# Where a block's epilogue stands in VectorE's and ScalarE's order of tiles, in a graph layer bound by TensorE

**Profiler page.** The page is one execution under the profiler, slowest core; times in us unless marked ns, Lnnn a source line. Parts: engine busy times, 40 slices in busy tenths (PEclk is TensorE's granted clock), DMA queues, the critical chain, the costliest instruction groups (busy, mean ns, idle before and its releaser), DMA issues.

```text
span 924.4 us, 6368 instructions
## 1 busy us (share of the span) xinstructions
PE 913.8 (99%) x2458; PEld 433.6 (47%) x2458; DVE 850.4 (92%) x459; ACT 811.2 (88%) x340; POOL 186.8 (20%) x84
## 2 busy tenths in 40 slices
PE   8999999999999999999999999999999999999997
PEld 4554444444444444444444444444444444455545
DVE  6889999999999999999999899979999899997974
ACT  5989779989898999989799799997989889896981
POOL 0000000073000900046000640007300091001901
PEclk9999999999999999999999999999999999999999
DMA  9999978889887898878988789887988879887500
GB/s 343 404 425 430 374 300 344 333 302 340 308 320 284 311 330 325 296 276 335 333 296 319 282 316 330 318 288 281 338 325 302 319 283 332 317 306 278 199 23 25
DMA packets 40897, 281.73 MB, mean 305 GB/s; under 512 B 2976, under 2 KB 19616, under 8 KB 25376
## 3 DMA queue, kind: packets, MB, share of 16 engines
q1 hardware_dynamic: 32368, 276.77, 80.2%
q10 hardware_dynamic: 8496, 4.52, 1.6%
HBM read 277.09 MB, written 4.19 MB: 304 GB/s over the span
## 4 chain that ended last, share of the span: by engine, by line
PE 87%; SPq 4%; DVE 4%; DMA 2%; issue 2%; ACT 1%; POOL 0%; POOLq 0%; DVEq 0%
PE accT L827 74%; PE accT L836 10%; SPq L279 2%; DMA ring<-adj_tiles 2%; SPq L276 1%; DVE pair_mark L567 1%; PE turned L870 1%; PE last_acc L836 1%; DVE ring L518 1%; DVE ring L548 1%; DVE hid L513 1%; ACT ring L411 0%; ACT ring L415 0%; DVE marks L574 0%; PE turned L888 0%
## 5 line engine op out<-in xcount | busy, mean ns | idle before, releaser
L827 PE MATMUL accT<-ring,hid 128*128 128x512 f32 x1792 | 772.5, 592 | 2.1 <-ACT ring L415 1.3
L827 PEld LDWEIGHTS accT<-ring,hid 128*128 128x128 f32 x1792 | 339.0, 190 | 424.1 <-issue 420.7
L415 ACT ACTIVATE ring<-ring 128x4096 f32<-128x4096 f32 x121 | 434.0, 3615 | 4.9 <-DVE ring L518 2.3
L411 ACT ACTIVATE ring<-ring 128x4096 f32<-128x4096 f32 x83 | 299.7, 3611 | 71.5 <-DVE ring L548 68.8
L567 DVE SCALAR_TENSOR_TENSOR pair_mark<-ring 128x4096 bf16<-128x4096 f32 x60 | 265.2, 4419 | 27.3 <-issue 20.9
L518 DVE SCALAR_TENSOR_TENSOR ring<-ring 128x4096 f32<-128x4096 f32 (+2 forms) x58 | 187.0, 3242 | 8.3 <-DMA ring<-adj_tiles 7.9
L548 DVE TENSOR_SCALAR ring<-ring 128x4096 f32<-128x4096 f32 x83 | 187.2, 2285 | 2.5 <-DMA ring<-adj_tiles 2.5
L266 POOL TENSOR_TENSOR neg_mean<-moments,pool_const 128x8 f32<-128x8 f32 x7 | 15.1, 2155 | 691.8 <-DVE moments L615 691.8
L574 DVE TENSOR_TENSOR marks<-marks,pair_mark 128x4096 bf16<-128x4096 bf16 x60 | 137.5, 2292 | 2.0
L836 PE MATMUL accT<-ring,hid 128*128 128x512 f32 (+1 forms) x256 | 104.2, 540 | 0.0
L836 PEld LDWEIGHTS accT<-ring,hid 128*128 128x128 f32 x256 | 45.0, 191 | 35.5 <-issue 31.3
(11 more groups left out here) (66 smaller groups left out, 208.8 us busy)
## 6 DMA issues: line engine op xcount, KB each, us to landing
ring<-adj_tiles SPq DMA_DIRECT2D x121, 2048.0 KB, 7.7
ring<-adj_tiles SPq DMA_DIRECT2D x27, 512.0 KB, 13.5
x_sb<-x SPq DMA_DIRECT2D x8, 512.0 KB, 9.0
hid<-xT_tiles SPq DMA_DIRECT2D x15, 256.0 KB, 13.7
out<-norm_sb ACTq DMA_DIRECT2D x7, 512.0 KB, 8.8
ring<-adj_tiles SPq DMA_DIRECT2D x2, 256.0 KB, 3.8
hid<-xT_tiles ACTq DMA_DIRECT2D x1, 256.0 KB, 3.4
out<-norm_sb ACTq DMA_DIRECT2D x1, 256.0 KB, 2.3
```

The source lines that it names most:

```text
L411: nc.scalar.activation(ring[:, t % R, :, :], ring[:, t % R, :, :], ACT.Square).then_inc(act_squared, 1)
L415: nc.scalar.activation(ring[:, t % R, :, :], ring[:, t % R, :, :], ACT.Tanh).then_inc(filtered, 1)
L827: last = nc.tensor.matmul(accT[:, parity, a, :], hid[:, t, c * D:(c + 1) * D], ring[:, t % R, c, a * BANK:(a + 1) * BANK], start=(t == 0 a ...
```

**Old kernel.**

| what | before |
|---|---|
| median of 3 runs | 926.74 us (925.82 to 927.77) |
| the profiled execution | 926.27 us, span 924.4 us |
| PE busy | 913.8 us (99%) |
| DVE busy | 850.4 us (92%) |
| ACT busy | 811.2 us (88%) |
| POOL busy | 186.8 us (20%) |
| PE, 512-column passes of L827 | 772.5 us for 1792 |
| granted TensorE clock | 0.999 |
| epilogue on VectorE, one block | 1.22 (bias) + 1.23 (relu, x) + 1.65 (8 statistics) + 0.64 us (8 aggregates) |
| GpSimd, last block's statistics | 852.1 to 878.6 us |

**Computes.**

```python
def layer(h, adj, simlar, W_proj, b_proj, W_gcn, b_gcn):       # simlar is adj
    filt = jnp.tanh(adj * simlar) * (adj > 0)
    vals, idx = jax.lax.top_k(filt, 350)                       # 8192 x 8192, rows with few non-zeros
    ...
    h2 = jnp.tanh(h @ W_proj + b_proj)                         # 8192 x 128
    return jax.nn.relu(new_adj @ (h2 @ W_gcn) + b_gcn)
x = layernorm(x + layer(x, adj, adj, ...), axis=-1)            # mean and variance over 128
```

**Change tried.** The epilogue on VectorE is cut into two halves of four groups (a group is 128 rows), the first behind tile 8 and the second behind tile 10; all eight aggregates stand in the second. ScalarE scales four groups behind tile 13 and four behind tile 14, and issues the store behind the second. In the last block both halves of the scaling stand behind tile 15. The slow path for rows with many non-zeros keeps the old functions.

```diff
-        AT_EVACUATE, AT_PROJECT, AT_COUNT, AT_ADD, AT_NORM, AT_LOAD_X = 4, 5, 6, 9, 14, 2
+        AT_EVACUATE, AT_PROJECT, AT_COUNT, AT_ADD, AT_NORM, AT_LOAD_X = 4, 5, 6, (8, 10), (13, 14), 2
...
+            def normalise_first_half(e):
+                act.wait_ge(shift_ready, e + 1)
+                if e > 0:
+                    act.wait_ge(stored, 16 * e)
+                for k in range(TC):
+                    last = nc.scalar.activation(norm_sb[:, k, :], y_sb[:, k, :], ACT.Identity,
+                                                bias=shift[:, k:k + 1], scale=rstd[:, k:k + 1])
+                last.then_inc(half_normed, 1)
+
+            def normalise_second_half(e, target):
+                for k in range(TC, GROUPS):
+                    last = nc.scalar.activation(norm_sb[:, k, :], y_sb[:, k, :], ACT.Identity,
+                                                bias=shift[:, k:k + 1], scale=rstd[:, k:k + 1])
+                last.then_inc(normed, 1)
+                act.wait_ge(half_normed, e + 1)
+                act.wait_ge(normed, e + 1)
+                act.dma_start(target, norm_sb[:, :, :]).then_inc(stored, 16)
...
-                    if not first and t == (AT_NORM if b < NIB - 1 else NT - 1):
-                        normalise(b - 1, out_rows[b - 1], GROUPS)
+                    if not first and t == (AT_NORM[0] if b < NIB - 1 else NT - 1):
+                        normalise_first_half(b - 1)
+                    if not first and t == (AT_NORM[1] if b < NIB - 1 else NT - 1):
+                        normalise_second_half(b - 1, out_rows[b - 1])
...
+            def add_and_measure_first_half(e):
+
+                ys, xs = y_sb[:, 0:TC, :], x_sb[:, 0:TC, :]
+                dve.wait_ge(projected, e + 1)
+                if e > 0:
+                    dve.wait_ge(normed, e)
+                nc.vector.tensor_tensor(ys, turned[:, 0, :].rearrange("p (k d) -> p k d", d=D),
+                                        bias_g.unsqueeze(1).broadcast_to([P, TC, D]), ALU.add).then_inc(half_biased, 1)
+                dve.wait_ge(x_loaded, 16 * (e + 1))
+                dve.wait_ge(half_biased, 2 * e + 1)
+                nc.vector.scalar_tensor_tensor(out=ys, in0=ys, scalar=0.0, in1=xs, op0=ALU.max,
+                                               op1=ALU.add).then_inc(half_added, 1)
+                dve.wait_ge(half_added, e + 1)
+                for k in range(TC):
+                    last = nc.vector.bn_stats(bn[:, k, :], y_sb[:, k, :])
+                last.then_inc(half_measured, 1)
+
+            def add_and_measure_second_half(e):
+                ys, xs = y_sb[:, TC:GROUPS, :], x_sb[:, TC:GROUPS, :]
...
+                last.then_inc(measured, 1)
+                dve.wait_ge(half_measured, e + 1)
+                dve.wait_ge(measured, e + 1)
+                for k in range(GROUPS):
+                    last = nc.vector.bn_aggr(moments[:, k, :], bn[:, k, :])
+                last.then_inc(aggregated, 1)
...
-                    if t == AT_ADD:
-                        add_and_measure(b - 1, GROUPS, b)
+                    if t == AT_ADD[0]:
+                        add_and_measure_first_half(b - 1)
+                    if t == AT_ADD[1]:
+                        add_and_measure_second_half(b - 1)
```

**Forecast.** TensorE was taken to bound the kernel, with time added only where a tile comes later than it wants. 926.7 us plus 6.8 to 8.4 us, and a little for the middle, gave 934.8 us (range 931.0 to 940.0).

**Outcome.** The kernel now needs 0.8% more time.

| | before | changed |
|---|---|---|
| median | 926.31 us (4 runs, 925.82 to 927.77) | 933.88 us (4 runs, 933.11 to 935.51) |
| the profiled execution | 926.27 us, span 924.4 us | 935.51 us, span 933.7 us |
| spans of the other runs | | 931.3, 932.2, 931.9 us |
| PE / DVE / ACT busy | 913.8 / 850.4 / 811.2 us | 917.7 / 852.6 / 813.7 us |
| VectorE waited for the projection | 16.0 us in 4 of 7 epilogues | 19.3 us in all 7 (1.1 to 4.2 us each) |

The ratio is 1.008 (0.8% slower, 95% interval 1.0068 to 1.0092).

What follows compares the result with a forecast made beforehand.

Steps and rivals of the forecast that it cites:

- the old margin: Middle blocks before the change: ScalarE ends tile 15 at 673.8 us, TensorE wants it at 685.2.
- The forecast of where TensorE stalls: Last block, tile 15: ready at 902.0 us, wanted at 895.2, so a slack of 1.6 us becomes a 6.8 us stall.
- the old end of tile 15: Last block before the change: tile 15 ends on ScalarE at 854.2 + 11 x 3.6 = 893.6 us.
- The upper end, 8.4 us: Last block: the last marks and folds on VectorE come 8.4 us later; upper figure of the added time.
- "A little for the middle": Middle blocks: tile 15 ends at 684.5 us, wanted at 685.2; a stall of some tenths per block possible, none likely.
- "has to sit through those 9 us": VectorE behind tile 8 arrives a relu (2.3), mark (4.4) and add (2.3) earlier and waits that long for the projection.
- The strongest way to no loss: VectorE and ScalarE work up their lead before the last tiles; tile 15 in time, 926.5 us; within 0.2%: chance 0.10.

**Why the prediction was right.**

The forecast was 934.8 us (931.0 to 940.0), by a stall of 6.8 to 8.4 us in the last block and a little for the middle blocks; measured were 933.88 us. Its path in the last block was right. Its picture of how long VectorE waits was wrong, it put a term at the upper end that was not on the path, and the old margin that it read for the middle blocks holds for four of the six.

**The main cause.** VectorE's first half of the epilogue waits for the projection that TensorE makes behind tile 5. Put behind tile 8 instead of tile 9, this wait comes before the relu of tile 9, a mark and an add, 9 us of work that VectorE used to do ahead of it. They now follow the projection, while some 2.5 us of the epilogue have moved behind tile 10; so tile 10 reaches ScalarE 6.4 us later, and in the last block, where TensorE takes five tiles at 3.44 us each while ScalarE needs up to 7.2 us for one, tile 15 is ready 7.1 us after TensorE wants it. With that order in the last block alone the kernel took 933.39 us, against 926.47 us without it; with the halves behind tiles 9 and 10 in all blocks it took 927.00 us.

With the new order in all blocks but the last it still took 932.28 us: the order in the earlier blocks brings VectorE late into the last one, and the two causes overlap.

**The forecast of where TensorE stalls** was that in the last block the old slack of 1.6 us at tile 15 becomes a stall of 6.8 us. Measured: a wait of 3.27 us before tile 14, slow passes, a wait of 2.04 us before tile 15, in all 7.1 us at tile 15 and 7.3 us at the projection behind it. Less the 2.1 us by which this execution started late, tile 10 started at 860.6 us (forecast 860.5), the square of tile 12 ended at 876.7 (876.7), tile 15 ended at 902.3 (902.0). The missing 0.3 us is a wait of ScalarE for the relu of tile 14: VectorE is the later of the two for longer than the sum had it. A small slip stands in the sum for the old end of tile 15: eleven operations of 3.6 us from 854.2 come to 893.8, not 893.6, but the trace before has 893.6.

**The upper end, 8.4 us**, was for the case that VectorE's last marks and folds decide. They end 8.6 us later (913.9 - 2.1 against 903.2), but the chain of work that ended last runs from tile 15's products along TensorE, and the loss is 7.3 us. This term was not on the path. The point forecast of 934.8 us stands 8.1 us above its base of 926.7 us; the traces show 7.3 us and the medians 7.6 us. The 0.5 to 0.8 us too much are this term and the allowance for the middle together.

**"A little for the middle"** was also too much. The forecast had ScalarE end tile 15 of a middle block at 684.5 us, by the later epilogue, 26.5 us of GpSimd and the scaling, and TensorE want it at 685.2. Measured, with the 2.1 us taken off, were 684.7 and 685.3: a margin of 0.6 us. The other five middle blocks had 0.5 or 0.6 us too, and TensorE had no gap in any. It held, but by so little that the forecast could not have promised it. The old margin of over 11 us was read from one block; in blocks 1 and 2 it was 2.9 and 6.2 us, as VectorE came to their epilogues 8.6 and 5.4 us after the projection. There the change delayed tile 15 by only 2.4 and 5.7 us, since VectorE now comes to the wait in time in every block and the rest is counted from the projection. The forecast's new end of tile 15, added up from the projection, so held for all six; its old margin did not.

**That VectorE, standing behind tile 8, "has to sit through those 9 us"** of relu, mark and add was wrong as a picture of the changed kernel. In the last block it waits 4.2 us, less than the 5.0 us before, and in the others 1.1 to 4.2 us. From one projection to the next are 111.7 to 111.9 us, and VectorE is busy for 103.9 to 104.2 of them; a wait of 14 us in every block has no room. Only with the new order in the last block alone does it wait 14.9 us, once. With the new order in blocks 1 to 6 and the old one in the last, VectorE came to the last epilogue 5.6 us after the projection and TensorE stalled 3.5 us in the profiled execution, which took 930.09 us. The forecast time was not touched by this, since its sum starts from the projection, which ends the wait however long it is.

**The strongest way to no loss**, that VectorE and ScalarE work up their lead before the last tiles, was not seen: the lateness grows, from 6.4 us at tile 10 to 8.7 us at the end of tile 15, and behind the projection ScalarE waits for VectorE three times, 1.6, 1.7 and 0.3 us. The scaling in halves alone left the kernel at 926.06 us, so the shorter blocks it makes on ScalarE buy nothing.

The relu of tile 9 needed nothing of the projection, and yet started only after it and the first half of the epilogue, because it stands behind them in VectorE's list; VectorE stood idle for 4.2 us meanwhile. The Trainium skill ("Trainium Architecture — The Big Picture", "Inside one NeuronCore") says that each engine has its own instruction stream and that the engines meet only through semaphores. The trace agrees.

**What to carry to other kernels.**

Moving an operation that waits for another engine to an earlier place in a list puts the work that stood between the two places behind the event that ends the wait. Count the delay from that event. The length of the wait itself misleads: in the last block it became shorter (5.0 to 4.2 us) while the kernel lost 7.6 us.

Look for the place with the least slack, in every block and not in one. In blocks 3 to 6 tile 15 came 10.8 to 11.1 us later out of a margin of 11.4 to 11.7 us, and TensorE had no gap; the last block, where TensorE takes tiles twice as fast, had 1.6 us of slack and paid for all. A lead that is lost in blocks where it does no harm is missing in the block where it counts: with the new order in those blocks alone the kernel took 932.28 us.

**What the runs showed of the hardware that I had not expected.**

**TensorE's clock after a gap.** In the changed kernel the gap of 3.27 us before tile 14 was followed by slow passes: eight took 5.11 us, against 3.70 us in a kernel that had the change in blocks 1 to 6 and the old order in the last block, and the granted clock fell (stretches of 3 us: length, busy time and count by engine PE, PEld, DVE, ACT, POOL, then granted clock, DMA share, GB/s):

```profile
896.00:899.00 3.00, 1.71 (x2) 0.84 (x3) 2.76 (x2) 3.00 (x2) 0.00 (x0) 0.63 0.00 0
899.00:902.00 3.00, 3.00 (x7) 1.18 (x5) 0.00 (x0) 2.97 (x2) 0.00 (x0) 0.81 0.00 0
```

A mean below 1.00 means that part of the stretch ran at the lower of the two levels, 1.2 instead of 2.4 GHz. With the cut in the last block alone a gap of 3.25 us came with the same: stretches at 0.81 and 0.62, and eight passes in 5.36 us. In the profiled execution of the kernel with the old order in the last block a gap of 3.45 us, not shorter, was followed by no fall at all:

```profile
899.00:902.00 3.00, 3.00 (x8) 1.33 (x9) 3.00 (x1) 2.85 (x8) 0.00 (x0) 1.00 0.00 0
```

The Trainium skill ("TensorE: Matmul & The Clock Gate", "Part 1") says that an idle TensorE goes to half clock and that activity lifts it again. The trace of the changed kernel agrees, with 0.63 and 0.81 at the end of its gap and behind it; the last one shows that such a gap need not bring it. In the changed kernel the slow passes cost nothing that counts, since they ran while tile 15 was still being made: with TensorE kept busy through both gaps by products that nothing uses, the kernel took 934.43 us against 933.88 us (0.86% and 0.80% over the kernel before).

**The start.** It differs from execution to execution. In these traces the last block's first pass began between 880.92 us (the scaling alone) and 883.55 us (the changed kernel), with all of the difference made in the first 110 us; in the changed kernel TensorE waited 2.70 us for a load of the features there, and its granted clock was 0.55 from 9 to 12 us (in the kernel before the longest such wait was 1.4 us). Of two single profiles that differ by less than 3 us, compare the offsets first.
